# Two ScalarE instructions on the edge types moved within the first steps of a graph-attention and mixture-of-experts kernel

### Which function is being tuned?

```python
def gnn(hidden, adj, a0, a1, a2, a3):
    e0, e1, e2, e3 = [leaky_relu(einsum('bid,bjd->bij', hidden * a, hidden), 0.2) for a in (a0, a1, a2, a3)]
    alpha = -9e15 everywhere; alpha = where(adj == k + 1, e_k, alpha) for k in 0..3
    return matmul(softmax(alpha, axis=-1), hidden)

x = x + gnn(layernorm(x), adj, a0, a1, a2, a3)
x = x + ffn(layernorm(x), gate_w, gate_b, w1, w2, w3)   # softmax gate, top 2 of 16, silu(x w1) * (x w2) w3
```

### Which lines change?

In the step s = -1, ScalarE writes the first group's two squares directly behind the copy of its edge types, ahead of the normed rows; they stood in step 0, behind those rows. In step 0, ScalarE copies the second group's edge types at the head of the step, ahead of the turned rows `hT` and their scaled copies of the first group; it stood behind those. All other steps keep their order.

```diff
+            def squares(g):
+                act.wait_ge(s_adj[g % 2], (g // 2 + 1) * 16)
+                wait(act, s_S, g - 1)
+                for k in range(SQUARES):
+                    last = nc.scalar.activation(pen[:, g % 2, k, :], adjt[:, g % 2, :], ACT.Square,
+                                                scale=ROOT, bias=shift[:, k:k + 1])
+                last.then_inc(s_squares, 1)
+
+            def edges_copied(g):
+                act.wait_ge(s_adj[g % 2], (g // 2 + 1) * 16)
+                wait(act, s_pen, g)
+                nc.scalar.activation(adjb, adjt[:, g % 2, :], ACT.Copy).then_inc(s_adjb, 1)
+
             def step(s, on):
                 b = s % 2
                 if pair(s, 6) is not None:
                     second_gate(pair(s, 6))
-                if on(0):
-                    act.wait_ge(s_adj[s % 2], (s // 2 + 1) * 16)
-                    wait(act, s_S, s - 1)
-                    for k in range(SQUARES):
-                        last = nc.scalar.activation(pen[:, s % 2, k, :], adjt[:, s % 2, :], ACT.Square,
-                                                    scale=ROOT, bias=shift[:, k:k + 1])
-                    last.then_inc(s_squares, 1)
+                if on(0) and s > 0:
+                    squares(s)
                 if s == 0:
+                    edges_copied(1)
                     act.wait_ge(s_small, 6 * 16)
                 if on(0):
                     act.wait_ge(s_hTp, s + 1)
...
-                if on(-1):
-                    g = s + 1
-                    act.wait_ge(s_adj[g % 2], (g // 2 + 1) * 16)
-                    wait(act, s_pen, g)
-                    nc.scalar.activation(adjb, adjt[:, g % 2, :], ACT.Copy).then_inc(s_adjb, 1)
+                if on(-1) and s != 0:
+                    edges_copied(s + 1)
+                if s == -1:
+                    squares(0)
```

### What does the profiler show before the change?

The page is one execution under the profiler, slowest core; times in us unless marked ns, Lnnn a source line. Parts: engine busy times, 40 slices in busy tenths (PEclk is TensorE's granted clock), DMA queues, the critical chain, the costliest instruction groups (busy, mean ns, idle before and its releaser), DMA issues.

```text
span 725.0 us, 17694 instructions
## 1 busy us (share of the span) xinstructions
PE 690.4 (95%) x4377; PEld 559.1 (77%) x4378; DVE 554.7 (77%) x1850; ACT 501.1 (69%) x1127; POOL 519.2 (72%) x673
## 2 busy tenths in 40 slices
PE   7799999999999999899999999999899999999996
PEld 3356666666666666688999999999699999999995
DVE  3789999999999999888777777776365556566563
ACT  7999999999999995445555555557344444555562
POOL 4235777777777777777777777777576777766666
PEclk9999999999999999999999999999899999999998
DMA  5243444453333311415556664443567777765420
GB/s 161 72 125 114 136 133 134 143 148 94 93 90 93 94 46 34 123 55 152 168 155 204 192 184 139 143 148 108 120 148 150 153 155 155 176 154 141 132 81 10
DMA packets 128765, 91.62 MB, mean 126 GB/s; under 512 B 38137, under 2 KB 120319, under 8 KB 128672
## 3 DMA queue, kind: packets, MB, share of 16 engines
q1 hardware_dynamic: 108448, 52.77, 29.9%
q0 software_dynamic: 15616, 34.51, 14.3%
q10 hardware_dynamic: 4608, 3.26, 1.4%
HBM read 46.44 MB, written 41.35 MB: 121 GB/s over the span
## 4 chain that ended last, share of the span: by engine, by line
PE 51%; ACT 30%; issue 10%; POOL 4%; DVE 3%; DMA 1%; ACTq 0%; POOLq 0%; SPq 0%; DVEq 0%
PE psS L1440 30%; PE bank L1461 15%; ACT late L739 8%; ACT h L768 7%; ACT late L747 6%; POOL out_dram L688 3%; ACT late L729 3%; ACT hT L737 3%; PE bank L1427 3%; ACT x1T L719 2%; PE psS L1334 1%; POOL second_list L677 1%; DVE late L1020 0%; DMA X<-in_x_dram 0%; PE bank L1307 0%
## 5 line engine op out<-in xcount | busy, mean ns | idle before, releaser
L1440 PE MATMUL psS<-X,we 128*128 128x256 f32 (+1 forms) x1280 | 247.1, 340 | 1.8 <-ACT X L811 1.7
L1440 PEld LDWEIGHTS psS<-X,we 128*128 128x128 f32 x1280 | 200.0, 192 | 18.2 <-ACT X L811 2.8
L1120 DVE TENSOR_TENSOR X<-silu,psS 128x512 f32<-128x512 f32 x144 | 98.9, 687 | 118.0 <-PE psS L1440 107.2
L688 POOL DMA_INDIRECT out_dram<-xin x144 | 142.5, 989 | 60.2 <-issue 47.2
L677 POOL DMA_INDIRECT second_list<-xin x144 | 145.1, 1008 | 43.8 <-issue 38.4
L629 POOL DMA_INDIRECT first_list<-stage,slot x128 | 129.0, 1008 | 51.6 <-issue 35.0
L1461 PE MATMUL bank<-wts,X 128*128 (+1 forms) x1152 | 153.8, 276 | 0.9 <-issue 0.7
L800 ACT ACTIVATE silu<-psS 128x512 f32<-128x512 f32 x144 | 85.9, 597 | 90.7 <-PE psS L1440 87.7
L1461 PEld LDWEIGHTS bank<-wts,X 128*128 128x128 f32 x1152 | 143.0, 192 | 5.3 <-issue 2.7
L792 ACT ACTIVATE we<-wts 128x512 f32 x160 | 98.4, 630 | 50.2 <-PE psS L1440 33.7
L1334 PE MATMUL psS<-late,hT 128*128 128x512 f32 x256 | 117.1, 600 | 1.9 <-ACT late L739 1.9
(11 more groups left out here) (171 smaller groups left out, 945.4 us busy)
## 6 DMA issues: line engine op xcount, KB each, us to landing
X<-in_x_dram SPq DMA_DIRECT2D x32, 256.0 KB, 2.9
late<-in_adj_dram SPq DMA_DIRECT2D x32, 256.0 KB
xin<-first_list SPq DMA_DIRECT2D x48, 134.0 KB
xin<-second_list SPq DMA_DIRECT2D x48, 132.0 KB
wts<-in_L_ffn_w_dram SPq DMA_DIRECT2D x48, 128.0 KB
xin<-second_list SPq DMA_DIRECT2D x45, 134.0 KB
xin<-first_list SPq DMA_DIRECT2D x48, 67.0 KB
second_list<-xin POOLq DMA_INDIRECT x144
```

The lines of the kernel that those rows point to most:

```text
L688: pool.indirect_dma_start(out_rows[:, :], bass.IndirectOffsetOnAxis(ap=xin[:, at, k, DEST:DEST + 1].bitcast(i32), axis=0), xin[:, at, k, 0 ...
L1120: v.tensor_tensor(hid[:, u % HIDS, :], silu[:, u % 2, :], psU[u % 2], ALU.mult).then_inc(s_hid[u % TURNS], 1)
L1440: last = mm(out[:, c * W2 + rows.start:c * W2 + rows.stop], at[:, half * H + c * P:half * H + (c + 1) * P], xT[:, u % XTS, rows], start=Tr ...
```

### How fast was the old version?

| What | Value |
|---|---|
| Time, median of 3 runs | 726.93 us (726.44 to 727.20) |
| The profiled execution: its own time, its span | 726.51 us, 725.0 us |
| ScalarE busy in the window from 60 to 120 us | 60.00 us of 60 |
| VectorE in the same window | 59.65 us of 60 |
| TensorE in the same window | 57.67 us of 60 |
| VectorE writes the first group's two planes (line 1055) | 7.40 us, for 0.47 us |
| SyncE issues the load of the third group's edge types | 9.34 us |
| TensorE idle before the first group's scores | 1.85 us, to 12.14 us |
| TensorE idle before the third group's rows are turned | 2.81 us, to 20.25 us |

### What was expected?

The prediction took ScalarE's queue as the bound: hT 1.1 us late, less 0.5 for the copy no longer paid later, puts the graph stage about 0.6 us later, at 727.5 us, with 8 chances in 10 for 726.2 to 729.0.

### Did it help?

Run time stayed within half a per cent, up by 0.22%.

The changed kernel takes 728.21 us (median of 22 runs, 726.11 to 729.75) against 726.49 us before (22 runs, 722.70 to 728.35). The ratio is 1.0022 with a 95% interval of 1.0014 to 1.0030: 1.0 to 2.2 us slower. The profiled execution took 727.83 us with a span of 726.3 us.

What follows compares the result with a forecast made beforehand.

Steps and rivals of the forecast that it cites:

- The squares fit into the pause ahead of the first normed rows: ScalarE's 1.21 us pause after the first copy: the two squares (1.32 us) fit, rows still start near 6.44.
- The copy finds no data: Second group's copy ahead of hT: ScalarE stalls from 8.0 to about 9.8 us, hT starts near 10.35, 1.1 late.
- the landing: Load of the second group's edge types, issued at 5.80 behind the third group's x: lands at about 9.8 us.
- the gain without a wait: Second group's copy on ScalarE: were the edge types there at 8 us, the change would gain 0.8 us.
- The net of 0.6 us: Second normed rows on ScalarE, and the whole graph stage with them: about 0.6 us later.
- within 0.2%: Whole kernel's time: outcome within 0.2% of the kernel before, given chance 0.70.
- The shift is carried to the end: ScalarE's queue, hardly stopping from the first normed rows: a shift lasts to the graph stage's end; expert stage starts behind.
- The way to clearly slower that I named: Load queue: early squares release two 256 KB loads at once, edge types land 1.7 us later still, time 729.3.

### Why the forecast held in its range and still named the wrong size

The main cause of the 1.7 us (726.49 to 728.21) is the moved copy of the second group's edge types. It makes ScalarE wait 1.6 to 2.2 us for data that land at 9.8 to 10.3 us. With their load issued earlier the wait was gone, and so was the added time (ratio to the kernel before 0.9992, interval 0.9979 to 1.0006, against 1.0022, interval 1.0014 to 1.0030). The wait costs in two ways. Where TensorE's clock held behind it, the graph stage ended 0.5 us late; in two of three executions the granted clock fell to its lower level (1.2 instead of 2.4 GHz) in the pause that the wait lengthens, or within half a microsecond behind it, and the graph stage ended 1.9 and 2.8 us late.

I forecast 727.5 us, 0.6 above the 726.93 that I had. Measured were 728.21 us, 1.7 above the 726.49 of the longer series. So the direction and the range (726.2 to 729.0) held, but the shift was sized at a third of what it is, and the time itself looks closer than the shift because the base stood 0.4 us high: that part is luck.

**The squares fit into the pause ahead of the first normed rows: right.** These rows started at 6.36 to 6.57 us, against 6.44 to 6.57 before. With the squares alone moved, the turned rows hT started at 8.96 us instead of 9.22, where I had said 8.95, and the time did not change measurably (ratio 0.9998, interval 0.9982 to 1.0013).

**The copy finds no data: right, and the landing nearly so.** I put the landing at 9.8 us, from the landing of the x load ahead of it (9.03) and the spacing of the first two loads (0.9). It was 10.30, 9.95 and 9.80. With this one load issued ahead of the small constants, the copy ran at 8.16 without a stall. The third group's normed rows then came 0.6 us earlier than in the kernel before, where I had put the gain without a wait at 0.8.

**The net of 0.6 us: right as far as it goes, but a term was missing.** I took the 1.1 us that hT comes late less the 0.5 us of the copy that is no longer paid behind it, and put the second normed rows 0.6 us late. They came 1.1, 0.7 and 0.6 us late, by when the load landed. Where the clock held, the third normed rows came at 19.12 us instead of 18.58 (the mean of three before), still 0.5 us late. With more idle matmuls on TensorE (products whose result nobody reads) and the clock held in both kernels, ScalarE's first copy of turned attention weights, which stands behind the first scores, came at 27.20 against 26.58, 0.6 apart. But the stall also lengthens TensorE's pause ahead of the first scores, from 1.85 to between 2.9 and 3.4 us. In two executions of three the first four score matmuls then took 3.54 and 3.78 us instead of 1.98. The second group's rows are turned behind the first half of these scores in TensorE's program order, so ScalarE waited another 1.47 and 1.98 us ahead of the second group's hT, and the third normed rows came 2.7 and 2.8 us late. I had two pauses in my table, 1.85 and 2.81 us, and the trace showed eight scores behind the second at 5.29 us instead of the 3.60 of a later group; I drew no price from that. This step failed: the cost of the longer pause on TensorE was put at nothing, 0.6 us was the best case of the three, and the chance of 0.70 for "within 0.2%" hung on it.

The Trainium skill says, on the page "TensorE: Matmul & The Clock Gate", section "HAM oscillation — how this bites in real kernels", that a wait for data between groups of matmuls can let the clock drop, so that the next group starts at the lower one. This case's trace agrees: a granted clock of 0.76 from 14 to 21 us, where the kernel before had 0.98. With 18 idle matmuls instead of 6 ahead of the first scores, the changed kernel measured 1.0003 (0.9988 to 1.0017), and the kernel before with idle matmuls in both pauses 0.9999 (0.9984 to 1.0015). That fits a wait worth 0.6 us alone, though such intervals are too wide to show it.

**The shift is carried to the end: right.** Eight needless copies on ScalarE put the end of the graph stage 3.8 us later and the time 3.3 us higher (ratio 1.0045). In three executions of each kernel the distance from the first copy of turned attention weights to the end of the graph stage varies by 0.2 us.

**The way to clearly slower that I named was not the one.** I feared that the loads released early would hold the awaited one back by 1.7 us. With the copy moved alone, and those loads issued late, it landed at 9.88 us in one execution, inside the 9.80 to 10.30 of the whole change. The Trainium skill says, on the page "DMA: Bandwidth & Descriptors", section "Queues, rings and completion order", that descriptors of a queue are consumed in ring order on each DMA engine. The landing times agree with that: what stands behind in the queue cost 0.4 us at most in these four executions.

**What stays open.** That the longer pause makes the fall of the clock more likely is not shown. With the copy moved and no idle matmuls added ahead of the first scores, it fell in two of four executions, behind pauses of 2.9 to 3.4 us; with pauses of 1.3 to 1.9 us and six idle matmuls as before, it fell in one of seven.

The start of the expert stage varies too: the activations of its first two tiles start 4.0 to 5.7 us apart. Of the 14 profiled executions of all versions, the eight whose graph stage ended by 297.8 us show more than 4.02 us six times, the six that ended at 298.2 or later never. In five of the six the first eight expert matmuls took 2.7 to 3.4 us instead of 1.99, at the lower clock; in the sixth (4.85 us apart) the clock was granted in full and TensorE waited 0.57 us for VectorE. If that is a rule, a late graph stage gets a part back; what decides it wasn't found. It may also hide small gains: the kernel before with TensorE kept busy in both pauses ended the graph stage 0.8 us earlier and measured 0.9999 (0.9984 to 1.0015).

### What carries over to other kernels?

Before an instruction is moved forward in an engine's queue, find when its operand lands: a pause that fits its duration is no use if the data isn't there, and everything behind it waits. Then follow the wait to the other engines, since a longer pause ahead of a group of matmuls can cost more than the wait itself. If a move is wanted for its order, move the load with it: with the load issued early the same change went from 1.0022 back to 0.9992 (0.9979 to 1.0006). With ten idle matmuls on TensorE in a later pause as well it measured 0.9981 (0.9969 to 0.9994), but these matmuls alone, in the kernel before, measured 0.9985 (0.9971 to 1.0000): the moved instructions themselves gained nothing that the times resolve.

### What did the runs show of the hardware?

The idle time alone did not tell whether TensorE's clock would fall. Ahead of the same four score matmuls it held after 2.87 and 3.13 us, and fell after 3.23 and 3.44 us, but it also fell once after 1.86 us, where the kernel before held in three executions after 1.85 or 1.86. Nor did it always fall in the idle time: after 3.23 us of it the clock was down (0.50) before the scores began, but after 3.44 and 1.86 us it was still granted in full when they began, and fell within the next half microsecond.

What TensorE had run earlier mattered. The second group's eight score matmuls took 5.29 us behind a pause of 2.81 us in the kernel before, and 3.60 us behind a pause of the same 2.81 us where 20 more idle matmuls had run earlier. Over all versions they took 3.60 us in each of the five executions with idle matmuls added ahead of the first or the second group's scores, and 4.69 to 5.30 us in eight of the nine without (3.67 us in the ninth).
